# The wide attentions of a four-layer network on one core: another order of the steps in a list that all engines follow

**Profiler page.** One profiled execution on the slowest core, in us unless ns is written; L12 is line 12 of the kernel. 1 busy time (PEld: TensorE's weight loads), 2 busy tenths in 40 slices (PEclk: granted clock), 3 DMA queues, 4 the chain that ended last, 5 costly groups with the idle time before them and its releaser, 6 DMA issues. The chain is left out here.

```text
span 6388.4 us, 70513 instructions
## 1 busy us (share of the span) xinstructions
PE 5446.6 (85%) x25520; PEld 3249.6 (51%) x25520; DVE 4201.2 (66%) x7564; ACT 2481.5 (39%) x4246; POOL 1350.3 (21%) x799
## 2 busy tenths in 40 slices
PE   5888888888788868886888779999699969999798
PEld 2433334433444436664677534343388843333687
DVE  5666666554666668786777755555476766666787
ACT  3455544542555531111122134445444425545222
POOL 1443344440333322221222300000000022222000
PEclk8999999999999989897999879999899979999899
DMA  1000000000000000003000042323100023332000
GB/s 50 4 4 4 4 4 4 1 5 5 20 7 7 4 14 1 1 1 119 1 1 1 20 73 40 70 47 60 45 1 1 1 47 73 73 70 37 26 1 27
DMA packets 121232, 155.02 MB, mean 24 GB/s; under 512 B 18739, under 2 KB 75509, under 8 KB 120629
## 3 DMA queue, kind: packets, MB, share of 16 engines
q1 hardware_dynamic: 120886, 150.51, 10.7%
HBM read 112.72 MB, written 37.75 MB: 24 GB/s over the span
## 5 line engine op out<-in xcount | busy, mean ns | idle before, releaser
L416 POOL TENSOR_TENSOR l0x_SU<-l0x_SU,l0x_PT 128x1024 f32<-128x1024 f32 x192 | 462.7, 2410 | 340.7 <-ACT l0x_PT L632 339.6
L1423 DVE TENSOR_REDUCE l2x_negm<-l2x_d 128x2 bf16<-128x1024 f32 x256 | 315.0, 1231 | 251.0 <-PE l2x_d L1178 244.3
L1423 DVE TENSOR_REDUCE l3x_negm<-l3x_d 128x2 bf16<-128x1024 f32 x256 | 311.5, 1228 | 156.1 <-PE l3x_d L1175 152.1
L632 ACT ACTIVATE l0x_PT<-l0x_a 128x512 f32<-128x512 f32 x512 | 279.8, 595 | 343.4 <-PE l0x_a L522 340.5
L799 DVE TENSOR_REDUCE l0x_mpart<-l0x_d 128x2 f32<-128x1024 f32 x256 | 305.8, 1217 | 144.9 <-PE l0x_d L492 140.9
L1291 ACT ACTIVATE l2x_PT<-l2x_a 128x512 f32<-128x512 f32 x512 | 278.0, 595 | 299.9 <-PE l2x_a L1206 299.2
L1291 ACT ACTIVATE l3x_PT<-l3x_a 128x512 f32<-128x512 f32 x512 | 278.0, 595 | 225.1 <-PE l3x_a L1206 225.0
L2650 PE MATMUL l1c_d<-l1f_XS,l1c_CT 128*128 128x256 f32 x1024 | 258.3, 403 | 59.1 <-DVEq L2157 40.6
L533 PE MATMUL l0x_o<-l0x_PT,l0x_V 128*64 128x512 f32 x1024 | 298.6, 663 | 8.3 <-ACT l0x_OS L638 8.3
L521 PE MATMUL l0x_a<-l0x_QA,l0x_KHI 128*128 128x512 f32 x512 | 243.3, 475 | 63.8 <-ACT l0x_PT L632 63.8
L2296 ACT ACTIVATE l1a_LC<-l1a_LC 128x512 f32<-128x512 f32 x134 | 84.6, 632 | 519.2 <-DVEq L2239 519.2
(11 more groups left out here) (561 smaller groups left out, 14073.7 us busy)
## 6 DMA issues: line engine op xcount, KB each, us to landing
l1b_EW<-in_L_expert_w SPq DMA_DIRECT2D x16, 1024.0 KB, 9.3
l2x_scr<-l2x_KN SPq DMA_DIRECT2D x16, 1024.0 KB, 4.3
l3x_scr<-l3x_KN SPq DMA_DIRECT2D x16, 1024.0 KB, 4.3
l2x_KD<-l2x_scr SPq DMA_DIRECT2D x96, 128.0 KB, 6.6
l2x_QD<-l2x_scr SPq DMA_DIRECT2D x96, 128.0 KB, 9.3
l3x_KD<-l3x_scr SPq DMA_DIRECT2D x96, 128.0 KB, 5.8
l3x_QD<-l3x_scr SPq DMA_DIRECT2D x96, 128.0 KB, 8.7
X<-in_x SPq DMA_DIRECT2D x1, 4096.0 KB, 14.2
```

The lines of the kernel that those rows point to most:

```text
L416: nc.gpsimd.tensor_tensor(total, so_far, PT[:, i % NPAIR, :, :], ALU.add).then_inc(s_su, 1)
L632: nc.scalar.activation(PT[:, i % NPAIR, e, :], A.slot(fill)[:, :], ACT.Exp).then_inc(A.emptied, 1)
L1423: nc.vector.tensor_reduce(dst[:, 2 * h:2 * h + 2, 0], out[:, :, :], AX.X, ALU.max, negate=True)\
```

**Timings so far.**

- time, median of 3 (lowest, highest): 6410.35 us (6405.32, 6424.17)
- profiled execution: time / span: 6390.22 us / 6388.4 us
- PE busy in the span: 5446.6 us (85%)
- DVE / ACT / POOL busy: 4201.2 / 2481.5 / 1350.3 us
- mean granted TensorE clock: 0.936
- layer 0 attention (`l0x_`), from its first exponential to its last: 104.0 to 1384.9 us
- layer 1 attention (`l1x_`), the same: 1638.6 to 2317.0 us

**Computes.**

```python
def _L0_xattn_ref(x, latents, ...):        # x: context, latents: the normed stream
    xn, ln = layer_norm(x, gamma_x, beta_x), layer_norm(latents, gamma_l, beta_l)
    q = (ln @ Wq) ; kv_x = xn @ Wkv ; kv_l = ln @ Wkv       # 512 + 512 keys
    k_x = rope_rotate_k(k_x)                                # only the context's keys
    q = transpose(q) * scale
    k, v = concatenate([k_x, k_l], axis=2), concatenate([v_x, v_l], axis=2)
    attn = softmax(einsum('bhid,bhjd->bhij', q, k), axis=-1)
    return einsum('bhij,bhjd->bhid', attn, v).reshape(b, m, INNER) @ Wo

def _L1_xattn_ref(x, context, Wq, Wk, Wv, Wo, bo):          # 512 keys, no rotation
    attn = softmax(einsum('bhnd,bhmd->bhnm', q, k) * scale, axis=-1)
    return einsum('bhnm,bhmd->bhnd', attn, v).reshape(B, N, INNER) @ Wo + bo

x = x + tanh(g_xattn[0]) * _L0_xattn_ref(ctx_1024, _layernorm(x), ...)
x = x + tanh(g_ffn[0]) * _L0_ffn_ref(_layernorm(x), ...)
x = x + tanh(g_xattn[1]) * _L1_xattn_ref(_layernorm(x), ctx_1024, ...)   # and so on, to layer 3
```

**Patch.**

`wide_order` is written anew. In layer 0 each place takes one `mx`: the last four maxima of step n+1 at places 0 to 3 of step n, the first four of step n+2 at places 4 to 7 (before: one at place 1, two at 3, one each at 4, 5 and 6, two at 7). The maxima go by halves of the keys, own keys first. `k` and `q` come last in places 0 and 2, and what empties them (`kr` and `kl`; `ql`) comes first in places 1 and 3, ahead of that place's `pv` and `oc`. `sm` and `at` move from places 4 and 6 to 5 and 7, `out` from the last place of the next sequence's step 0 to place 0 of its step 1, `xT` and `cT` from one place to two. In layer 1 the maxima likewise come one a place, `k` and `q` come last in places 0 and 1 and are emptied first in places 1 and 2, and `sm` stays at 2, `at` and `mr` at 3.

```diff
--- before.py
+++ after.py
@@ -179,90 +179,79 @@
 
     NS = WIDE_STEPS
     N = B * NS
-    at = {}
+    at, lns = {}, {}
 
     def put(step, place, *items):
         at.setdefault((step + place // KC, place % KC), []).extend(items)
 
-    def produce(m):
-        ks = [("k", m)], ([("kr", m)] if rope else []) + [("kl", m)], [("kc", m)] if rope else []
-        return ks, [("q", m)], [("ql", m)]
-
     def norm(b):
         return [("ln", b, i) for i in range(x_pieces + c_pieces)]
 
-    ahead = F // 2 - (F == 8)
+    if KC == 8:
+        ahead, maxima, first_maxima = 4, {0: [4], 1: [5], 2: [6], 3: [7]}, {4: [0], 5: [1], 6: [2], 7: [3]}
+        made = ({2: ["kc"]}, {0: ["k"], 2: ["q"]}, {1: ["kr", "kl"], 3: ["ql"]})
+        at_sum, at_at, at_row, at_out, turns = 5, 7, 6, (1, 0), (4, 6)
+    else:
+        ahead, maxima, first_maxima = 2, {0: [2], 1: [3]}, {2: [0], 3: [1]}
+        made = ({}, {0: ["k"], 1: ["q"]}, {1: ["kl"], 2: ["ql"]})
+        at_sum, at_at, at_row, at_out, turns = 2, 3, 3, (1, 1), (2, 3)
     opening = norm(0) + [("xT", 0), ("cT", 0)]
     for m in range(2):
-        (k, kl, kc), q, ql = produce(m)
-        opening += k + kl + q + ql + kc
+        opening += [(kind, m) for kind in (["k", "kr", "kl", "kc"] if rope else ["k", "kl"]) + ["q", "ql"]]
     opening += [("v", 0, kc) for kc in range(KC)]
     opening += [("mx", 0, f) for f in range(F)] + [("mr", 0)] + [("mx", 1, f) for f in range(ahead)]
-    for n in range(N + 1):
+    for n in range(N):
         b, s = n // NS, n % NS
-        if n < N:
-            (k, kl, kc), q, ql = produce(n + 2)
-            if KC == 8:
-                maxima = {1: [3], 3: [4, 5], 4: [6], 5: [7]}
-            else:
-                maxima = {1: [2], 2: [3]}
-            for p in range(KC):
-                if p >= 2:
-                    put(n, p, ("pv", n, p - 2))
-                    if s == NS - 1 and b + 1 < B:
-                        put(n, p, ("v", b + 1, p - 2))
-                elif n:
-                    put(n, p, ("pv", n - 1, KC - 2 + p))
-                    if s == 0:
-                        put(n, p, ("v", b, KC - 2 + p))
-                    if p == 1:
-                        put(n, p, ("oc", n - 1))
-                if n + 2 < N:
-                    if p == 0:
-                        put(n, p, *k)
-                    elif p == 1:
-                        put(n, p, *kl)
-                if n + 1 < N:
-                    put(n, p, *[("mx", n + 1, f) for f in maxima.get(p, [])][:1])
-                if n + 2 < N and KC == 4 and p == 1:
-                    put(n, p, *q)
-                if n + 2 < N and KC == 8 and p == 2:
-                    put(n, p, *(kc + q))
-                if n + 2 < N and p == (3 if KC == 8 else 2):
-                    at[n, p].insert(0, ql[0])
-                if n + 1 < N:
-                    put(n, p, *[("mx", n + 1, f) for f in maxima.get(p, [])][1:])
-                if n and p == KC // 2:
-                    put(n, p, ("sm", n - 1))
-                if n and p == KC - 2 + (KC == 4):
-                    put(n, p, ("at", n - 1))
-                if p == KC - 2 + (KC == 4) and n + 1 < N:
-                    put(n, p, ("mr", n + 1))
-                if p >= KC - 2 and n + 2 < N:
-                    share = range(ahead) if KC == 4 else (range(1) if p == KC - 2 else range(1, ahead))
-                    if KC == 8 or p == KC - 1:
-                        put(n, p, *[("mx", n + 2, f) for f in share])
-                if n and s == 0 and p == KC - 1:
-                    put(n, p, ("out", b - 1))
-            if s == 0 and b + 1 < B:
-                first = NS * b - NS // 2 if b else 0
-                end = (NS * b + 2) * KC - 3
-                items = norm(b + 1)
-                for i, item in enumerate(items):
-                    place = first * KC + 1 + i * (end - first * KC - 1) // len(items)
-                    at.setdefault((place // KC, place % KC), []).append(item)
-                put(NS * b + 1, KC - 2, ("xT", b + 1), ("cT", b + 1))
-        else:
-            for kc in (KC - 2, KC - 1):
-                put(n, 0, ("pv", n - 1, kc))
-            put(n, 0, ("oc", n - 1), ("sm", n - 1), ("at", n - 1), ("out", b - 1))
+        for p in range(KC):
+            plain, begun, ended = ([(kind, n + 2) for kind in part.get(p, [])] for part in made)
+            if n + 2 < N:
+                at.setdefault((n, p), [])[0:0] = ended
+            if p >= 2:
+                put(n, p, ("pv", n, p - 2))
+                if s == NS - 1 and b + 1 < B:
+                    put(n, p, ("v", b + 1, p - 2))
+            elif n:
+                put(n, p, ("pv", n - 1, KC - 2 + p))
+                if s == 0:
+                    put(n, p, ("v", b, KC - 2 + p))
+                if p == 1:
+                    put(n, p, ("oc", n - 1))
+            if n + 1 < N:
+                put(n, p, *[("mx", n + 1, f) for f in maxima.get(p, [])])
+            if n + 2 < N:
+                put(n, p, *plain)
+            if n + 1 < N and p == at_row:
+                put(n, p, ("mr", n + 1))
+            if n + 2 < N:
+                put(n, p, *[("mx", n + 2, f) for f in first_maxima.get(p, [])])
+            if n and p == at_sum:
+                put(n, p, ("sm", n - 1))
+            if n and p == at_at:
+                put(n, p, ("at", n - 1))
+            for i in range(2):
+                if s == 1 and b + 1 < B and p == turns[i]:
+                    put(n, p, ((("xT", "cT")[i]), b + 1))
+            if n >= NS and s == at_out[0] and p == at_out[1]:
+                put(n, p, ("out", b - 1))
+            if n + 2 < N:
+                put(n, p, *begun)
+        if s == 0 and b + 1 < B:
+            first = NS * b - NS // 2 if b else 0
+            end = (NS * b + 1) * KC + turns[0]
+            items = norm(b + 1)
+            for i, item in enumerate(items):
+                place = first * KC + 1 + i * (end - first * KC - 1) // len(items)
+                lns.setdefault((place // KC, place % KC), []).append(item)
+    for kc in (KC - 2, KC - 1):
+        put(N, 0, ("pv", N - 1, kc))
+    put(N, 0, ("oc", N - 1), ("sm", N - 1), ("at", N - 1), ("out", B - 1))
     steps = opening
     for n in range(N + 1):
         for p in range(KC):
             if n < N:
                 steps.append(("st", n, p))
-            steps += at.pop((n, p), [])
-    assert not at and len(set(steps)) == len(steps)
+            steps += at.pop((n, p), []) + lns.pop((n, p), [])
+    assert not at and not lns and len(set(steps)) == len(steps)
     return steps
 
 
@@ -480,13 +469,12 @@
                     last.then_inc(A.filled, 1)
                 elif kind == "mx":
                     n, f = step[1:]
-                    qc, kh = f // KH, f % KH
+                    qc, kh = f % T, KH - 1 - f // T
                     if f == 0:
-                        if rope:
-                            pe.wait_ge(s_kh, n + 1)
-                        if KH == 2 or not rope:
-                            pe.wait_ge(s_kp, n + 1)
+                        pe.wait_ge(s_kp, n + 1)
                         Dv.wait_emptied(pe, ("q", n))
+                    if rope and f == T:
+                        pe.wait_ge(s_kh, n + 1)
                     Dv.wait_room(pe, step)
                     for e in range(2):
                         last = pe.matmul(Dv.slot(step)[:, e, :], QA[:, n % SLOTS, e, qc * P:(qc + 1) * P],
```

**Outcome.** The kernel now needs 0.63% more time.

| | before | after |
|---|---|---|
| time, median of 8 | 6409.39 us | 6456.61 us (6439.42 to 6466.46) |
| ratio | | 1.0063, 95% interval 1.0045 to 1.0081 |
| profiled span | 6388.4 us | 6456.7 us |
| layer 0 attention, first to last exponential | 1280.9 us | 1322.9 us |
| PE in it: busy / idle / granted clock | 1101.0 / 180.0 us / 0.94 | 1111.3 / 211.7 us / 0.91 |

The change made the kernel slower by 0.63% (the ratio of the means, 40 us); the medians differ by 47 us. The two attentions give 42 and 5 us. The profiled spans differ by 68 us; the other 21 lie in stages whose code is the same, nearly all behind layer 1's attention. The profiled execution of the kernel before took 6390.22 us, 19 us under its median, so these 21 us are not put down to the change.

A forecast was written before the change was run, and what follows sets the result against it. The prediction took TensorE to bound both attentions, with only its idle times to win or lose. It summed -98 + 78 - 13 + 8 = -25 us, to 6385 us, range 6325 to 6440.

The forecast's parts named there:

- the gain that it set against it: Layer 0 attention: TensorE's waits for maxima and their buffers (55 us) and for the emptied `q` (43 us) go, 98 us.
- The wait for the copy: Layer 0, place 1: behind `kr`'s casts, the first `pv` waits some 2.5 us longer in about 31 steps, 78 us lost.
- this joining of the waits: Layer 0: waits behind `k` and for `oc` join, the clock falls, 64 us more lost, giving 6450 us; slower by over 0.3%: 0.24.
- The waits for finished maxima: Layer 0: with one maximum a place, waits for maxima before `mr` (42.2 us) and their buffers (12.8) go, 55 us gained.
- The wait for the emptied queries: Layer 0: two other tiles between `q` and the next user of its buffer, so the 43 us wait goes.
- The wait for a score buffer: Layer 0, behind the copies of `k`: 63.8 us stay, as TensorE has the same work before the next scores.
- Layer 1: Layer 1 attention: `out` leaves the burst of maxima, 13 us gained, against 8 us lost to longer waits for `q`.
- The first maximum of step n+2: Layer 1: it waits for the `q` just made, 15 waits longer by about half a us each, estimated 8 us lost.

**Why the prediction was wrong.**

It forecast a gain of 25 us; the kernel lost 47 us. The cause is one move: in the layer 0 attention the casts of the rotated keys (`kr`, 2.50 us on ScalarE) now stand ahead of the copy that frees the output bank (`oc`), and the first weighted sum (`pv`) of each step waits for that copy, 84.5 us in all where it waited 8.3. The prediction had that wait in its sum; what failed is the gain that it set against it, 98 us in the layer 0 attention, of which 38 came. With these casts alone put back behind the copy, the changed kernel took 6369.35 us, 0.62% less than the kernel before (0.9938, 0.9918 to 0.9959); with them alone moved ahead, the kernel before took 1.45% more (1.0145, 1.0119 to 1.0171).

- **The wait for the copy, forecast at 78 us: right as a wait, too low as a price.** It grew by 76 us. But it falls close behind the wait for a score buffer (0.7 us of work lies between them in the step at 585 us of the trace), and the clock goes down more behind the pair: in the 22 steps with a score-buffer wait of 2.3 to 2.4 us, the granted clock of the 4.7 us behind was 0.75 in the mean before (1.00 in 6 steps) and 0.56 after (at most 0.68 in any). Put back, the casts gave the attention 80 us (1322.9 to 1242.7): 62 of idle time (211.7 to 149.7) and 18 of busy time (1111.3 to 1093.3; clock 0.91 to 0.94). Moved alone in the kernel before, they cost 98 us: 57 idle, 41 busy. The prediction had named this joining of the waits, at 64 us, as what could overturn it, and left it out of the sum; by these two pairs of runs it is 18 to 41 us. The Trainium skill (TensorE: Matmul & The Clock Gate, Part 1: The HAM clock gate) says that the clock is gated to half or full by how busy the engine has been of late; the trace agrees, with 0.53 in the 4.7 us behind 6.3 us in which PE worked 0.98 us.

- **The waits for finished maxima (`negm`) and for the buffers of maxima that VectorE has still to reduce (`mpart`), forecast to go with 55 us once each place makes one maximum: the step that failed.** Those of the two kinds came to 64.8 us before (42.2 for `negm`, 22.6 for `mpart`) and to 54.2 us after, all of it `mpart`: 11 us went, and 18 with the casts put back (46.7). The bursts of maxima were taken for their cause. In the main it was the layer norm, whose pieces stand among the maxima in VectorE's order: with the norm of sequences 1 to 7 left out they are 8.3 us in the kernel before and none in the changed one. Moving the maxima in the main moved the place at which TensorE meets a late VectorE. One such place, VectorE in the changed kernel:

```profile
647.37 0.77 DVE L57 TENSOR_SCALAR l0x_mv<-l0x_mv 128x4 f32<-128x4 f32 x1
...
648.38 2.27 DVE L59 TENSOR_SCALAR l0x_y<-l0x_t 128x4 int32<-128x4 int32 x1
...
650.88 2.24 DVE L63 TENSOR_TENSOR l0x_t<-l0x_t,l0x_mv 128x4 f32<-128x4 f32 x1
...
653.36 0.16 DVE L65 TENSOR_TENSOR l0x_y<-l0x_y,l0x_t 128x4 f32<-128x4 f32 x1
653.56 1.23 DVE L787 TENSOR_REDUCE l0x_mpart<-l0x_d 128x2 f32<-128x1024 f32 x1
```

  GpSimd in the same stretch, three additions one behind the other:

```profile
645.74 7.37 POOL L405 TENSOR_TENSOR l0x_SU<-l0x_SU,l0x_PT 128x1024 f32<-128x1024 f32 x3 [5.16 <-ACT l0x_PT L620]
```

  And TensorE, whose sum of exponentials wants the buffer that the reduction at 653.56 empties:

```profile
654.93 1.79 PE L531 MATMUL l0x_d<-l0x_SU,l0x_ones 128*64 128x512 f32 x4 [4.70 <-DVE l0x_mpart L787]
```

  Seven instructions on four columns (the three left out take 0.16 to 0.17 us) took 6.1 us, because three of them (L57, L59, L63) end only where an addition on GpSimd ends: thirds of the 7.37 us end at about 648.2, 650.7 and 653.1. It is no single case: of the 360 instructions of these lines in the layer 0 norm of the changed kernel, 50 took over 0.4 us, and 47 of the 50 end within 0.15 us of the end of an addition. How much of the lateness is this, and how much the pieces' own length, no run separates. The Trainium skill (SBUF — State Buffer, Who interferes with whom) says that a VectorE instruction with two SBUF inputs, or in a 2-port mode, and a GpSimd instruction that reads SBUF shut each other out for a whole instruction; the trace agrees for L63 (two inputs, 2.24 us for its median of 0.16); which mode L57 and L59 ran in, no row shows.

- **The wait for the emptied queries, forecast to go with 43 us: it went, 38 us of it, but in part by luck.** With the casts put back behind the copy it is 28.4 us. So the new order is worth some 15 us of it, and some 23 went only because of the wait for the copy; by which path, no row shows. (With the casts alone moved ahead in the kernel before, it fell by 14.5.) The forecast put two tiles between `q` and the next user of its buffer; the list puts one there, before and after, and only the place of that user is later by one.

- **The wait for a score buffer, forecast to stay at 63.8 us: right,** 63.7.

- **Layer 1, forecast at -5 us (13 less for `out`, 8 more for the queries): it lost 5,** 678.4 to 683.4 us. In the other four traces it took 678.6 and 679.2 us with the old order and 683.7 and 686.4 with the new. `out`, whose wait of 13.1 us was to go, waits 9.8 us for the remainders of the keys (`KLO`). The first maximum of step n+2 was expected to wait about 8 us longer for the queries made just ahead of it than the sum of exponentials had (18.5). It waited 44.9 us, 30 times 1.5 us; that this is the wait for the queries is read from the code, the trace names no releaser.

Put together for layer 0, by waits: +76 for the copy, -38 for the queries, -42 for `negm`, +32 for `mpart`, +4 for a smaller one, 32 us of idle time; PE's busy time is 10 us longer; 42 us in all. Everything but the move of the casts gained 38 us there (1280.9 to 1242.7), where 98 had been forecast.

**What to carry to other kernels.**

In a list that several engines follow, an item moved "earlier" for one engine is also moved ahead of what another engine does there: look in each engine's order for what now stands in front of a copy that frees a bank. Before a wait is booked as gone, ask what the engine that ends it was busy with; if that work stays, the wait comes out at the next buffer. And a new wait close behind another can cost more than its length: here, made alone, 57 us of idle time came with 41 us of slower matmuls.

**What the runs showed of the hardware.**

The clock did not go by the amount of idle time alone, but also by how it lay: the layer 0 attention had 180 us of idle PE at a mean granted clock of 0.94 in the kernel before, 150 us at 0.94 in the changed kernel with the casts put back, and 148 us at 0.91 in the changed kernel without the norm, where nearly all of it (80.6 and 63.8 us) lies in pairs of waits. Small VectorE instructions of 0.16 to 0.17 us took 2.2 to 2.3 us where GpSimd's additions of 2.4 us were under way.
